# Second cross attention: scores of head pairs on row quarters of TensorE, value products on column quarters

## What was changed

Scores: instead of two products of 128 rows by 308 columns per group, there are four per group, product r with rows 32r to 32r+31 (a pair of heads) and that pair's own 154 columns. Piece r of both groups goes to PSUM bank r, group g at columns 154g, so four banks serve both groups, and all scores of a tile stand behind both groups' reads and are announced by one semaphore. Values: output columns are cut in four quarters of 32 (a pair of heads, 154 rows of the 616); quarter r sums only the two row pieces r and r+1 that hold its heads, where before every one of five pieces went over all 128 columns. VectorE reads the scores in the new layout; the order of the stages in a turn stays.

```diff
--- before.py
+++ after.py
@@ -1420,7 +1420,8 @@
         pT = m.sb("pT", [P, 2, GROUPS1, HJT, P])
         aT = m.sb("aT", [P, 2, GROUPS1, P])
         ps_x = m.ps("ps_x", [P, 512])
-        ps_s = m.ps("ps_s", [P, GROUPS1, 2, 512])
+        ps_s = m.ps("ps_s", [P, GH // 2, 512])
+        PAIR = 2 * CTX
         ps_p = m.ps("ps_p", [P, 2, 512])
         ps_o = m.ps("ps_o", [P, 512])
 
@@ -1428,8 +1429,9 @@
         s_stats, s_var, s_root, s_rstd = m.sem("s_stats"), m.sem("s_var"), m.sem("s_root"), m.sem("s_rstd")
         normed, turned, xT_in, queried, qT_in = (m.sem("normed"), m.sem("turned"), m.sem("xT_in"), m.sem("queried"),
                                                  m.sem("qT_in"))
-        pairs = ("scored", "maxed", "shifted", "exped", "summed", "inverted", "weighted", "pturned", "pT_in")
-        scored, maxed, shifted, exped, summed, inverted, weighted, pturned, pT_in = (
+        scored = m.sem("scored")
+        pairs = ("maxed", "shifted", "exped", "summed", "inverted", "weighted", "pturned", "pT_in")
+        maxed, shifted, exped, summed, inverted, weighted, pturned, pT_in = (
             [m.sem(f"{n}{g}") for g in range(GROUPS1)] for n in pairs)
         s_next = m.sem("s_next")
         attended, aT_in, projected, biased, added = (m.sem("attended"), m.sem("aT_in"), m.sem("projected"),
@@ -1453,7 +1455,7 @@
             for n, w in enumerate((wk, wv)):
                 for g in range(GROUPS1):
                     for k, rows in enumerate((P, C2)):
-                        mm = pe.matmul(ps_s[:, n, g, 0:BATCH * CTX], w[0:rows, k, g * P:(g + 1) * P],
+                        mm = pe.matmul(ps_s[:, GROUPS1 * n + g, 0:BATCH * CTX], w[0:rows, k, g * P:(g + 1) * P],
                                        ctx_sb[0:rows, k, :], start=k == 0, stop=k == 1)
                     mm.then_inc(prep_pe, 1)
 
@@ -1472,7 +1474,7 @@
                         mm.then_inc(prep_pe, 1)
                         n += 1
 
-            for s in (turned, queried, *scored, *pturned, attended, projected):
+            for s in (turned, queried, scored, *pturned, attended, projected):
                 pe.sem_inc(s, LEAD)
 
             def turn_p(t, s, g):
@@ -1492,10 +1494,12 @@
                     pe.wait_ge(qT_in, has(t))
                     for g in range(GROUPS1):
                         pe.wait_ge(shifted[g], one_ago(t))
-                        for half in range(2):
-                            mm = pe.matmul(ps_s[:, g, half, 0:HALF], qT[:, s, g, :],
-                                           kblk[:, s, g, half * HALF:(half + 1) * HALF], start=True, stop=True)
-                        mm.then_inc(scored[g], 1)
+                    for g in range(GROUPS1):
+                        for r in range(GH // 2):
+                            own = slice(32 * r, 32 * (r + 1))
+                            mm = pe.matmul(ps_s[:, r, g * PAIR:(g + 1) * PAIR], qT[own, s, g, :],
+                                           kblk[own, s, g, r * PAIR:(r + 1) * PAIR], start=True, stop=True)
+                    mm.then_inc(scored, 1)
                 if live(i - 3):
                     turn_p(i - 3, 1 - par, 1)
                 if live(i):
@@ -1529,10 +1533,12 @@
                     pe.wait_ge(pT_in[1], has(t))
                     pe.wait_ge(added, one_ago(t))
                     for g in range(GROUPS1):
-                        for j in range(HJT):
-                            rows = rows_of(j)
-                            mm = pe.matmul(ps_o[:, g * P:(g + 1) * P], vblk[0:rows, s, g, j, :],
-                                           pT[0:rows, s, g, j, :], start=j == 0, stop=j == HJT - 1)
+                        for n in range(2):
+                            for r in range(GH // 2):
+                                j, cols = r + n, slice(32 * r, 32 * (r + 1))
+                                rows = rows_of(j)
+                                mm = pe.matmul(ps_o[cols, g * P:(g + 1) * P], vblk[0:rows, s, g, j, cols],
+                                               pT[0:rows, s, g, j, :], start=n == 0, stop=n == 1)
                     mm.then_inc(attended, 1)
 
             turns(pe, LAG, turn)
@@ -1548,7 +1554,7 @@
                     for g in range(GROUPS1):
                         dve.scalar_tensor_tensor(
                             out=dst[:, b, g, :].rearrange("p (h j) -> p h j", h=GH),
-                            in0=ps_s[:, n, g, b * CTX:(b + 1) * CTX].unsqueeze(1).to_broadcast([P, GH, CTX]),
+                            in0=ps_s[:, GROUPS1 * n + g, b * CTX:(b + 1) * CTX].unsqueeze(1).to_broadcast([P, GH, CTX]),
                             scalar=bias[:, g:g + 1], in1=mask[:, :].unsqueeze(2).to_broadcast([P, GH, CTX]),
                             op0=ALU.add, op1=ALU.mult).then_inc(prep_dve, 1)
             blocks(0, kblk, bk_sb)
@@ -1576,15 +1582,15 @@
                 for g in range(GROUPS1):
                     if live(i - 1):
                         t, s = i - 1, 1 - par
-                        dve.wait_ge(scored[g], has(t))
-                        src = ps_s[:, g, :, 0:HALF].rearrange("p a (h j) -> p a h j", j=CTX)
-                        dve.tensor_reduce(mx[:, s, g, :].rearrange("p (a h) -> p a h", a=2), src, AX.X,
+                        dve.wait_ge(scored, has(t))
+                        src = ps_s[:, :, g * PAIR:(g + 1) * PAIR].rearrange("p a (h j) -> p a h j", j=CTX)
+                        dve.tensor_reduce(mx[:, s, g, :].rearrange("p (a h) -> p a h", h=2), src, AX.X,
                                           ALU.max).then_inc(maxed[g], 1)
                         dve.wait_ge(maxed[g], has(t))
                         dve.wait_ge(pturned[g], two_ago(t))
-                        dve.tensor_tensor(pr[:, s, g, :].rearrange("p (a h j) -> p a h j", a=2, j=CTX), src,
-                                          mx[:, s, g, :].rearrange("p (a h) -> p a h", a=2).unsqueeze(3)
-                                          .to_broadcast([P, 2, GH // 2, CTX]), ALU.subtract).then_inc(shifted[g], 1)
+                        dve.tensor_tensor(pr[:, s, g, :].rearrange("p (a h j) -> p a h j", h=2, j=CTX), src,
+                                          mx[:, s, g, :].rearrange("p (a h) -> p a h", h=2).unsqueeze(3)
+                                          .to_broadcast([P, GH // 2, 2, CTX]), ALU.subtract).then_inc(shifted[g], 1)
                     if g == 0 and live(i - 5):
                         t = i - 5
                         dve.wait_ge(projected, has(t))
@@ -1673,7 +1679,7 @@
                 if live(i):
                     t = i
                     act.wait_ge(queried, has(t))
-                    act.wait_ge(scored[1], two_ago(t))
+                    act.wait_ge(scored, two_ago(t))
                     act.activation(qT[:, par, 0, :], ps_x[:, 0:P], ACT.Identity, bias=bq_sb[:, 0:1])
                     act.activation(qT[:, par, 1, :], ps_x[:, P:2 * P], ACT.Identity, bias=bq_sb[:, 1:2]).then_inc(qT_in, 1)
                 if is_turn(i, 0):
```

## The computation

```python
def _L1_xattn_ref(x, y, Wq, bq, Wkv, bkv, Wo, bo):
    N_HEADS = 16
    b, l, d = x.shape
    m = y.shape[1]
    h = N_HEADS
    dh = d // h
    q = (jnp.einsum('bld,ed->ble', x, Wq) + bq).reshape(b, l, h, dh)
    kv = (jnp.einsum('bmc,ec->bme', y, Wkv) + bkv).reshape(b, m, h, 2 * dh)
    k, v = (kv[..., :dh], kv[..., dh:])
    scale = 1.0 / jnp.sqrt(jnp.asarray(dh, x.dtype))
    att = jax.nn.softmax(jnp.einsum('blhd,bmhd->blmh', q, k) * scale, axis=2)
    out = jnp.einsum('blmh,bmhd->blhd', att, v).reshape(b, l, d)
    return jnp.einsum('bld,ed->ble', out, Wo) + bo
...
x = x + _L1_xattn_ref(_layernorm(x, axis=-1), ctx_768, L1_xattn_Wq, ...)
```

## Baseline

| | before |
|---|---|
| median of 3 runs | 1048.03 us (1047.5 to 1050.14) |
| the profiled execution's own time, its span | 1047.58 us, 1045.7 us |
| mean granted TensorE clock | 0.899 of full speed |
| busy over the whole span | PE 81%, DVE 66%, ACT 55%, POOL 25% |
| second cross attention in the profile | from about 784 us (first scores) to about 920 us |

### One profiled run, no edit

One profiled execution on the slowest core, in us unless ns is written; L12 is line 12 of the kernel. 1 busy time (PEld: TensorE's weight loads), 2 busy tenths in 40 slices (PEclk: granted clock), 3 DMA queues, 4 the chain that ended last, 5 costly groups with the idle time before them and its releaser, 6 DMA issues. The chain is left out here.

```text
span 1045.7 us, 17248 instructions
## 1 busy us (share of the span) xinstructions
PE 849.7 (81%) x5805; PEld 472.8 (45%) x5811; DVE 694.8 (66%) x1070; ACT 577.9 (55%) x1227; POOL 257.2 (25%) x331
## 2 busy tenths in 40 slices
PE   6899775599999999999644999999157999838584
PEld 4688552022222222222242667667035888723343
DVE  4478555999999999995134223422458777467895
ACT  0433222189999999999601454444015555319795
POOL 6143241000000000000002344642106433233331
PEclk9999977589999999999856999999659999966988
DMA  6000003100010100322176122211520000000000
GB/s 180 1 0 0 1 31 123 36 24 20 26 32 21 31 27 23 93 58 81 46 240 212 56 61 63 69 61 47 176 76 1 2 0 0 1 1 0 21 31 31
DMA packets 42314, 52.35 MB, mean 50 GB/s; under 512 B 7528, under 2 KB 33384, under 8 KB 42112
## 3 DMA queue, kind: packets, MB, share of 16 engines
q1 hardware_dynamic: 38496, 41.17, 13.0%
q0 software_dynamic: 3744, 10.23, 3.2%
HBM read 37.37 MB, written 13.76 MB: 49 GB/s over the span
## 5 line engine op out<-in xcount | busy, mean ns | idle before, releaser
L825 DVE TENSOR_REDUCE att_mh<-att_ps_m 128x2 f32<-128x1024 f32 x256 | 295.0, 1220 | 16.2 <-PE att_ps_m L753 16.0
L879 ACT ACTIVATE att_e<-att_ps_s 128x512 f32<-128x512 f32 x512 | 277.1, 596 | 19.5 <-PE att_ps_s L772 11.4
L788 PE MATMUL att_ps_o<-att_e,attn_v 128*32 128x256 f32 x2048 | 163.7, 393 | 6.7 <-ACT att_o L867 6.7
L753 PE MATMUL att_ps_m<-attn_k,attn_q 48*128 48x512 bf16 x512 | 104.6, 405 | 23.2 <-DVE att_mh L825 11.7
L772 PE MATMUL att_ps_s<-attn_q,attn_k 51*128 51x512 bf16 x512 | 101.5, 393 | 9.1 <-ACT att_e L879 8.0
L788 PEld LDWEIGHTS att_ps_o<-att_e,attn_v 128*32 128x32 f32 x2048 | 41.3, 108 | 111.1 <-issue 54.6
L1208 ACT ACTIVATE moe_mla<-moe_ps_g,rw_b 128x128 f32<-128x128 f32 x156 | 44.5, 369 | 77.0 <-PE moe_ps_g L1148 75.6
L772 PEld LDWEIGHTS att_ps_s<-attn_q,attn_k 51*128 51x128 bf16 x512 | 25.1, 93 | 116.5 <-ACT att_e L879 109.6
L1158 PE MATMUL moe_ps_y<-moe_w,moe_mla 128*128 x312 | 74.1, 381 | 1.3 <-ACT moe_mla L1208 1.3
L1139 PE MATMUL moe_ps_h<-rw_w,moe_mla 128*128 x156 | 74.8, 603 | 0.3 <-ACT moe_mla L1199 0.3
L836 POOL CAST att_mp<-att_mf 128x16 bf16<-128x16 f32 x16 | 3.1, 196 | 288.2 <-DVE att_mf L818 288.2
(11 more groups left out here) (267 smaller groups left out, 1475.4 us busy)
## 6 DMA issues: line engine op xcount, KB each, us to landing
rw_w<-w_dram SPq DMA_DIRECT2D x8, 512.0 KB, 4.5
moe_w<-w_dram SPq DMA_DIRECT2D x8, 512.0 KB
rw_w<-moe_results SPq DMA_DIRECT2D x8, 512.0 KB, 7.4
qk_parts<-qkv_part SPq DMA_DIRECT2D x8, 384.0 KB, 3.3
X<-x_dram SPq DMA_DIRECT2D x1, 2048.0 KB, 11.2
moe_rows<-moe_mla SPq DMA_DIRECT2D x4, 512.0 KB, 2.9
out_dram<-X SPq DMA_DIRECT2D x8, 256.0 KB, 2.1
attn_q<-qk_parts SPq DMA_DIRECT2D x32, 48.0 KB
```

Source lines behind the costliest of these rows:

```text
L753: mm = pe.matmul(ps_m[:, i % 2, side, :], q[rows, s, c, t * P:(t + 1) * P], k[rows, g, c, half * 512:(half + 1) * 512], start=True, stop=True)
L788: mm = pe.matmul(ps_o[32 * j:32 * (j + 1), at], v[:, s // 2 % SLOTS, w, j, :], e[:, u % E_SLOTS, j, at], start=w == part == 0, stop=w == U ...
L825: dve.tensor_reduce(mh[:, s % 2, half, :, c, t], ps_m[:, i % 2, :, :], AX.X, ALU.max).then_inc(item_read, 1)
L879: act.activation(e[:, u % E_SLOTS, j, :], ps_s[:, n % BANKS, :], ACT.Exp).then_inc(step_read, 1)
```

## Measured

Faster: a run takes 2.3% less time than it did.

| | before | after |
|---|---|---|
| median | 1049.09 us (1047.5 to 1052.1, 4 runs) | 1024.62 us (1022.52 to 1027.26, 4 runs) |
| ratio | | 0.9765 (95% interval 0.9731 to 0.9798) |
| the profiled execution's own time, its span | 1047.58 us, 1045.7 us | 1027.26 us, 1025.4 us |
| mean granted TensorE clock | 0.899 | 0.889 |

The kernel became 24.5 us faster.

What follows compares the result with a forecast made beforehand. TensorE was taken to set the 7.68 us turn, VectorE close behind. About 16 us over 15 turns plus 4 us in the last four, 20 us, less 2 for start and unevenness, gave 1030 us, range 1021 to 1041.

Steps and rivals of the forecast that it cites:

- TensorE sets the turn, VectorE stands close behind: Turn of one 128-position tile, 7.68 us: TensorE has no gap, VectorE is busy about 6.2 us of it.
- Sizes of the pieces: Score and value products on TensorE: 40 to 50 ns apiece, scores 2.24 to 0.9 us, values 2.40 to 1.4 us.
- The steady turns: Turns with scores: about 1.05 us less in each of 15 turns, 16 us.
- VectorE's wait ahead of the addition to X: VectorE's 1.14 us wait for the output projection nearly closes, as the projection comes about 1 us earlier.
- The first maximum: VectorE's first maximum in a turn: now waits for both groups' scores, yet stays where it is.
- VectorE's 6.2 us a turn as the floor: VectorE's busy time, about 6.2 us a turn, is the floor under the loop of about 6.6 us.
- The loop as forecast: Maximum, subtraction, exponential, query copy, scores goes round in about 6.6 us a turn.
- The last turns: Last four turns, without scores, value products (2.47 us) in a serial chain: 1 us less each, 4 us.
- The slower rival: TensorE's clock falls from 1.00 to 0.5, its 5.4 us a turn nearly 10, time near 1075 us; chance of slower 0.08.

## Looking back

### Why the prediction was right

The forecast was 1030 us in a range of 1021 to 1041; measured were 1024.6 us. Forecast were 18 us less, measured 24.5.

**The main cause.** Narrow products on quarters of TensorE run four at a time. The same 16 score instructions of 154 columns took 0.81 us on quarters of 32 rows and 2.34 or 2.37 us over all 128 rows; less one instruction's 0.29 us and spread over 15 starts that is 35 ns from start to start on quarters, and (2.37 - 0.29) / 15 = 139 ns over full rows, a factor of 4.0. With only that undone in the changed kernel (same banks, order, widths and semaphore) it took 1044.6 us instead of 1024.6. So some 20 of the 24.5 us need the quarters of the scores, and the new PSUM layout and the single semaphore are not what gained. That it is the running beside each other, and not the smaller number of rows, other rows of the trace show. A single score product is shown with 289 ns over 32 rows and 293 ns over 128. And in the last layer of the changed kernel, where two products of 6 rows follow four of 128 rows, both kinds start some 0.22 us apart, (1.03 - 0.38) / 3 and 0.60 - 0.38:

```profile
974.91 1.03 PE L1922 MATMUL ffn_ps_y<-ffq_wq,ffn_q1T 128*128 128x512 bf16 x4
975.87 0.60 PE L1925 MATMUL ffn_ps_y<-ffnw_brows,ffn_cT 6*128 6x512 bf16 x2
```

By the Trainium skill, "TensorE: Matmul & The Clock Gate", Part 3, products whose operands start at partitions 0, 32, 64 and 96 run at the same time in the array, with a speedup of 3.07 measured for four of 512 columns. The trace agrees that they do; here the factor is 4.0 from start to start and 2.9 for the whole group (2.34 to 0.81 us). For the value products no run put the full width back into the changed form; their starts lie 26 ns apart against 112 before.

**"TensorE sets the turn, VectorE stands close behind": right, but what stood behind was a loop.** Before the change a turn took 7.68 us and TensorE had no gap. With the value products alone changed, they take 1.3 us less of TensorE a turn, yet the turn fell only to 7.49 us and the kernel to 1040.4 us: the loop scores, transposes, projection, addition to X, maximum, subtraction, exponential, query copy, scores took that long. With the scores alone changed the turn fell to 6.75 us and the kernel to 1035.8 us, held by TensorE's queue. Shorter values shorten only that queue, shorter scores both paths. So the two together give more than the sum: alone they took 0.20 and 0.94 us off a steady turn, together 1.34, which is 2 us over ten turns. The medians have more, 7.4 and 12.0 us alone and 24.5 together; that rest isn't explained, for in the profiles the stretch from the first scores to the last layer fell by 7.7 and 13.8 us alone and by 21.7 together.

**Sizes of the pieces: both estimated too long.** The forecast took 40 to 50 ns from piece to piece, so 0.9 us for scores and 1.4 us for values. Measured were 0.81 and 1.09 us, so 35 ns a piece for the scores and (1.09 - 0.27) / 31 = 26 ns for the values. The 36 ns taken from the self-attention belonged to pieces of 256 columns; the scores' have 154 and the values' 128.

**The steady turns: right in sum, and partly by luck.** Forecast was a loop of 6.6 us, so 1.05 us less in each of 15 turns, 16 us. From the first to the last score group the time fell from 111.6 to 95.7 us, by 15.9. But the gain of a steady turn was sized too small and the number of such turns too large. The last ten turns took 6.35 us and gave 13.5 us together. The first four gave 2.4 us, for there the pipeline had waited for the query copy before the change as well, and the clock was low (below). The fifth took 7.78 us and gave nothing.

**VectorE's wait ahead of the addition to X nearly closed, as forecast:** from 1.14 us to 0.28 and 0.36 us in alternate turns. The projection starts 1.63 instead of 2.84 us behind the scores (forecast: 1 us earlier). The first maximum didn't quite stay where it was: it starts 0.91 instead of 1.24 us behind the first score.

**"VectorE's 6.2 us a turn as the floor": mis-sized and not what stops it.** The 6.2 us came from a stretch of 20 us that isn't a whole number of turns; a whole turn of before has 5.95 us, one of after 5.85. When each softmax sum was cut to half its columns, 0.3 us less per sum, the turn stayed at 6.35 us and the kernel at 1024.4 us. When the query copy was moved ahead of the second exponential, which takes the exponential out of the loop, the turn fell to 5.93 us and the kernel to 1019.4 us. So the loop over the projection, VectorE and ScalarE holds the changed kernel; VectorE's work is next. The loop as forecast (maximum, subtraction, exponential, query copy, scores) left out the projection and the addition to X, which lie in it.

**The last turns: under-sized.** Forecast was 1 us in each of four; from the last scores to the last layer it was 5.8 us (27.5 to 21.7). Of these, 1.0 us lies between the last scores and the projection behind them (2.63 to 1.59 us), and 4.7 us in the four turns after that. There the values give up to 1.38 us a turn (2.47 to 1.09); with them alone changed the whole stretch fell by 4.6 us.

**The slower rival, a clock that falls because TensorE is thinner used: it didn't come in the steady turns, but something like it did while the pipeline fills.** In the steady turns the granted clock stays 1.00. In the filling the clock stood at 0.50 in both kernels when the first scores began. Before, it rose to 1.00 some 3 us later, within that first group, which kept TensorE busy for 3.68 us without a gap. In the changed kernel the group takes 1.41 us, and the clock rose only some 12 us after its start. The first group of before (start us, us) and two stretches (length, busy us and instructions of PE, PEld, DVE, ACT and POOL, granted clock, DMA share, GB/s):

```profile
784.02 3.68 PE L1496 MATMUL xa_ps_s<-xa_kblk,xa_qT 128*128 128x308 f32 x8
...
785.00:790.00 5.00, 4.08 (x17) 2.79 (x15) 3.43 (x5) 2.04 (x4) 0.00 (x0) 0.81 0.00 0
790.00:795.00 5.00, 2.99 (x13) 2.15 (x14) 3.96 (x7) 2.32 (x6) 3.07 (x3) 1.00 0.00 0
```

The same of after:

```profile
785.36 1.41 PE L1500 MATMUL xa_ps_s<-xa_kblk,xa_qT 32*128 32x154 f32 x16
...
785.00:790.00 5.00, 4.46 (x29) 3.10 (x27) 3.09 (x5) 3.15 (x5) 0.00 (x0) 0.50 0.00 0
790.00:795.00 5.00, 3.20 (x23) 2.49 (x24) 4.27 (x9) 2.15 (x5) 3.07 (x3) 0.50 0.00 0
```

This goes with the quarters of the scores in all eight profiles. In the three with scores over full rows (before, values alone changed, the changed kernel with full rows) the clock is up some 3 us behind the start of the first scores; in the five with scores on quarters it takes 12 to 20 us. From the changed kernel's turns I estimate its price at about 1 us: the two at half clock took 5.97 and 5.96 us, the next one, at full clock, 5.45, though each turn of the filling also has other work.

Later the changed kernel's clock reads 0.66 in one stretch of 5 us where that of before reads 1.00, behind a stretch in which TensorE was busy 2.93 of 5 us (before: 4.09):

```profile
805.00:810.00 5.00, 2.93 (x49) 2.37 (x49) 4.96 (x5) 2.50 (x7) 4.92 (x4) 1.00 0.01 3
810.00:815.00 5.00, 4.79 (x35) 4.23 (x35) 3.33 (x8) 2.41 (x6) 4.12 (x5) 0.66 0.05 12
```

The turn from 809.94 to 817.72 took 7.78 us instead of 6.35, so up to 1.4 us. None of the other seven profiles has this second fall. That thinner work caused either was not tested.

**Left open:** the profiled executions differ by 20.3 us and the medians by 24.5. The stretch from the first scores to the last layer accounts for 21.7 in the profiles (22.9 in the profile of the kernel whose softmax sums go over half the columns, which took 1024.4 us too and has no turn of 7.78 us); 1.3 us go the other way in code ahead of it that is the same. The rest up to 24.5, about 3 us, is no more than the spread of the runs (1022.5 to 1027.3 us) and wasn't traced further.

### What to carry to other kernels

Ask of each piece of work on the busiest engine on how many of the closing paths it lies: the work in the engine's own queue, and the loop through the other engines back to it. Here 1.3 us of TensorE's time taken from the values gave 0.2 us a turn, while 1.4 us taken from the scores, which lie in both, gave 0.9 us, and both together 1.3 us. Look at the granted clock too: the steady turns kept 1.00 here, but the filling ran at 0.50 for some 9 us longer than before. A block-diagonal product that is mostly zeros is a candidate for row or column quarters, and the price of a piece is the distance from start to start at its own width, not the duration of one.

### What the hardware showed that was not expected

- Going to and from quarters isn't quite free. Weight loads of TensorE in the kernel with the scores alone on row quarters (start us, us, and in brackets the idle time before):

```profile
851.46 0.57 PEld L1500 LDWEIGHTS xa_ps_s<-xa_kblk,xa_qT 32*128 32x128 f32 x16 [0.18 <-issue]
852.45 0.52 PEld L1485 LDWEIGHTS xa_ps_p<-ident,xa_pr 128*128 128x128 f32 x5 [0.41 <-issue]
```

  Before the change the loads of these groups follow each other without such a gap (those of the scores end at 851.24 us, the next begin at 851.30). The kernel with the scores alone changed has 0.18 us ahead of the quarters, where no other engine is waited for; of the 0.41 us behind them, 0.21 us are also a wait of TensorE for ScalarE's copy. The Trainium skill, "TensorEngine Tiling (Array Packing)", Key Properties, says that changing the tiling mode drains TensorE; the trace agrees as far as these gaps go, and no run here separates a drain from another cause of them.
- Four column quarters cost 26 ns a piece at 128 columns, start to start, beside (2.40 - 0.27) / 19 = 112 ns for full-width products: the loads of the 128x32 weights (32 in 0.82 us) kept up.
- The granted clock rose from 0.50 to 1.00 some 3 us behind the start of the first scores in each of the three kernels with full-row scores (that group took 3.68 to 3.87 us), and 12 to 20 us behind it in each of the five with scores on quarters (1.41 us). The cause wasn't tested.
